# One-hot tiles of a sort laid out by pairs of steps, so that matmul operands are read 4 bytes apart instead of 32

## The edit

The tiles of a chunk get a layout of 8 pairs of steps (`PAIRS`): the pair outermost, then the row or column, then the two steps of the pair innermost. `coded` has its two halves inside each pair. TensorE now takes step m as `m // 2` and `m % 2`, so its elements are 2 × 2 = 4 bytes apart. `iota16` repeats each number twice instead of 16 times and is read again for every pair; `col16`, `row16` and `turn16` are unchanged and are broadcast over the rows within each pair. The number and size of the DVE, ACT and TensorE instructions of the list stay the same; no wait is added, removed or moved.

```diff
-            iota16 = sbl("sort_iota16", [P, P, PER_CHUNK], F16)
+            PAIRS = PER_CHUNK // 2
+            iota16 = sbl("sort_iota16", [P, P, 2], F16)
...
             hot_slot = sq[:, :, :].rearrange("p t c -> p (t c)").bitcast(F16).rearrange(
-                "p (q r n) -> p q r n", q=2, n=PER_CHUNK)
+                "p (q m r n) -> p q m r n", q=2, m=PAIRS, n=2)
             hot_col = act_h[:, :, :].rearrange("p n c -> p (n c)").bitcast(F16)[:, 0:2 * COLS0 * PER_CHUNK].rearrange(
-                "p (q c n) -> p q c n", q=2, n=PER_CHUNK)
+                "p (q m c n) -> p q m c n", q=2, m=PAIRS, n=2)
             coded = hid[:, :, :, :].rearrange("p q n c -> p q (n c)").bitcast(F16)[:, :, 0:2 * COLS0 * PER_CHUNK].rearrange(
-                "p q (w c n) -> p q w c n", w=2, n=PER_CHUNK)
+                "p q (m w c n) -> p q m w c n", m=PAIRS, w=2, n=2)
...
-                    nc.scalar.copy(iota16[:, :, :], iota.unsqueeze(2).broadcast_to((P, P, PER_CHUNK)))
+                    nc.scalar.copy(iota16[:, :, :], iota.unsqueeze(2).broadcast_to((P, P, 2)))
...
-                        nc.scalar.activation(coded[:, n % 2, 0, :, :], hot_col[:, n % 2, :, :], ACT.Copy,
+                        nc.scalar.activation(coded[:, n % 2, :, 0, :, :], hot_col[:, n % 2, :, :, :], ACT.Copy,
                                              scale=pcol).then_inc(coded_row, 1)
...
                     def of_chunk(v, n, rows):
-                        return v[:, n * PER_CHUNK:(n + 1) * PER_CHUNK].unsqueeze(1).broadcast_to((P, rows, PER_CHUNK))
+                        return v[:, n * PER_CHUNK:(n + 1) * PER_CHUNK].rearrange(
+                            "p (m n) -> p m n", n=2).unsqueeze(2).broadcast_to((P, PAIRS, rows, 2))
+
+                    def every_pair(rows):
+                        return iota16[:, 0:rows, :].unsqueeze(1).broadcast_to((P, PAIRS, rows, 2))
...
-                        nc.vector.tensor_tensor(hot_col[:, n % 2, :, :], iota16[:, 0:COLS0, :], of_chunk(col16, n, COLS0),
+                        nc.vector.tensor_tensor(hot_col[:, n % 2, :, :, :], every_pair(COLS0), of_chunk(col16, n, COLS0),
                                                 ALU.is_equal).then_inc(s_hot, 1)
-                        nc.vector.tensor_tensor(hot_slot[:, n % 2, :, :], iota16[:, :, :], of_chunk(row16, n, P),
+                        nc.vector.tensor_tensor(hot_slot[:, n % 2, :, :, :], every_pair(P), of_chunk(row16, n, P),
                                                 ALU.is_equal)
...
-                        nc.vector.tensor_tensor(coded[:, n % 2, 1, :, :], hot_col[:, n % 2, :, :], of_chunk(turn16, n, COLS0),
+                        nc.vector.tensor_tensor(coded[:, n % 2, :, 1, :, :], hot_col[:, n % 2, :, :, :], of_chunk(turn16, n, COLS0),
                                                 ALU.mult).then_inc(coded_turn, 1)
...
-                            last = nc.tensor.matmul(ps[:, LIST, 0:2 * COLS0], hot_slot[:, n % 2, :, m],
-                                                    coded[:, n % 2, :, :, m].rearrange("p w c -> p (w c)"),
+                            last = nc.tensor.matmul(ps[:, LIST, 0:2 * COLS0], hot_slot[:, n % 2, m // 2, :, m % 2],
+                                                    coded[:, n % 2, m // 2, :, :, m % 2].rearrange("p w c -> p (w c)"),
```

## What the kernel has to compute

```python
def _L0_ffn_ref(x, router_w, w1, w2, w3):
    flat = x.reshape(-1, C)
    probs = jax.nn.softmax(flat @ router_w.T, axis=-1)
    topk_probs, topk_idx = jax.lax.top_k(probs, TOP_K)
    topk_probs = topk_probs / (jnp.sum(topk_probs, axis=-1, keepdims=True) + 1e-09)
    onehot = jax.nn.one_hot(topk_idx, N_EXPERTS, dtype=flat.dtype)
    gates = jnp.einsum('nk,nke->ne', topk_probs, onehot)
    h1 = jnp.einsum('nc,ehc->neh', flat, w1)
    h3 = jnp.einsum('nc,ehc->neh', flat, w3)
    h = jax.nn.silu(h1) * h3
    y = jnp.einsum('neh,ech->nec', h, w2)
    return jnp.einsum('ne,nec->nc', gates, y).reshape(B, T, C)
```

## Where the time went without the edit

| | us |
|---|---|
| median of 3 runs | 1077.66 |
| lowest and highest | 1077.41 and 1083.38 |
| the profiled execution | 1081.72 |
| its span, first to last instruction | 1079.9 |
| mean granted TensorE clock | 0.88 |

### One profiled run, no edit

The page is one execution under the profiler, slowest core; times in us unless marked ns, Lnnn a source line. Parts: engine busy times, 40 slices in busy tenths (PEclk is TensorE's granted clock), DMA queues, the critical chain, the costliest instruction groups (busy, mean ns, idle before and its releaser), DMA issues. The chain is left out here.

```text
span 1079.9 us, 21175 instructions
## 1 busy us (share of the span) xinstructions
PE 873.9 (81%) x6842; PEld 586.4 (54%) x6842; DVE 706.0 (65%) x1796; ACT 631.0 (58%) x1289; POOL 303.5 (28%) x337
## 2 busy tenths in 40 slices
PE   4992498999999528498988848995868999958497
PEld 2772247999999518366666634443543444425232
DVE  7795746654444276688888867887685545445775
ACT  4662124654444246688888836885756777746353
POOL 3156107777777532300000020112230001025100
PEclk9896569999999855599999978998887999979699
DMA  4001703310100210011111000001000000000000
GB/s 132 2 1 39 133 16 99 95 36 20 26 22 19 69 36 18 22 51 39 58 39 58 30 20 1 2 1 34 27 1 2 0 0 0 1 22 1 2 1 39
DMA packets 25272, 32.71 MB, mean 30 GB/s; under 512 B 11582, under 2 KB 14665, under 8 KB 24814
## 3 DMA queue, kind: packets, MB, share of 16 engines
q1 hardware_dynamic: 20206, 27.50, 9.1%
q0 software_dynamic: 4992, 4.22, 1.6%
HBM read 19.31 MB, written 4.91 MB: 22 GB/s over the span
## 5 line engine op out<-in xcount | busy, mean ns | idle before, releaser
L1824 DVE SCALAR_TENSOR_TENSOR routed_hid_stage<-ps,routed_act_stage 128x512 f32<-128x512 f32 (+1 forms) x117 | 70.5, 603 | 98.4 <-ACT routed_act_stage L1601 97.1
L1601 ACT ACTIVATE routed_act_stage<-ps 128x512 f32<-128x512 f32 x117 | 69.9, 598 | 86.4 <-PE ps L1909 86.4
L1919 PE MATMUL ps<-w_sb,routed_hid_stage 128*128 x936 | 117.7, 269 | 0.0
L1152 ACT ACTIVATE hid_stage<-ps,b_col_sb 128x512 f32<-128x512 f32 x192 | 116.2, 696 | 0.3 <-PE ps L1103 0.2
L1909 PE MATMUL ps<-routed_x_stage,w_sb 128*128 128x256 f16 x858 | 113.5, 273 | 2.1 <-DVE routed_hid_stage L1824 1.2
L1919 PEld LDWEIGHTS ps<-w_sb,routed_hid_stage 128*128 128x128 f32 x936 | 113.6, 192 | 1.4
L412 POOL TENSOR_TENSOR st_sb<-st_sb,neg_half_sb 128x4 f32 (+1 forms) x32 | 37.5, 1173 | 250.8 <-DVE st_sb L407 250.8
L1657 POOL DMA_INDIRECT routed_got_stage<-expert_rows,take_stage x78 | 82.5, 1058 | 73.7 <-DVE give_stage L1795 50.1
L1103 PE MATMUL ps<-x_sb,w_sb 128*128 (+1 forms) x384 | 96.1, 395 | 3.5 <-ACT hid_stage L1152 3.5
L1117 PE MATMUL ps<-hid_stage,w_sb 128*64 128x512 f32 x384 | 93.9, 608 | 1.3 <-DVE gated_stage L1184 1.3
L1909 PEld LDWEIGHTS ps<-routed_x_stage,w_sb 128*128 x858 | 83.4, 103 | 10.6 <-issue 2.6
(11 more groups left out here) (395 smaller groups left out, 1872.2 us busy)
## 6 DMA issues: line engine op xcount, KB each, us to landing
w_stage_sb<-f_w SPq DMA_DIRECT2D x32, 176.0 KB
x_sb<-w_sb SPq DMA_DIRECT2D x16, 256.0 KB, 2.4
rt_sb<-vals_stage SPq DMA_DIRECT2D x16, 256.0 KB, 2.3
rel_bias_sb<-bias_bands SPq DMA_DIRECT2D x16, 128.0 KB
w_stage_sb<-f_w SPq DMA_DIRECT2D x14, 128.0 KB, 3.0
w_sb<-f_w SPq DMA_DIRECT2D x1, 1536.0 KB
routed_got_stage<-expert_rows,take_stage POOLq DMA_INDIRECT x78, 2.5
expert_out<-routed_rows_stage,give_stage POOLq DMA_INDIRECT x78, 2.2
```

The costliest lines, as they stand in the source:

```text
L1152: nc.scalar.activation(hid[:, n % RING, :], ps[:, n % BATCH, :], func, bias=b1_col[:, b:b + 1], scale=UNSCALE).then_inc(h_act, 1)
L1601: nc.scalar.activation(act_h[:, n, :], ps[:, H1 + (q + n) % 2, :], ACT.Silu, scale=UNSCALE).then_inc(h_act, 1)
L1824: last = nc.vector.scalar_tensor_tensor(hid[:, q % 2, n, 0:full], ps[:, H3 + (q + n) % 2, 0:full], UNSCALE, act_h[:, n, 0:full], ALU.mult, ...
L1919: last = nc.tensor.matmul(ps[:, Y + q % 2, h * C:(h + 1) * C], hid[:, q % 2, n, a * BLK + h * P:a * BLK + (h + 1) * P], w2[:, bass.ds(e * ...
```

## On the chip

Faster: a run takes 1.2% less time than it did.

| us | before | changed | ratio, 95% interval |
|---|---|---|---|
| medians taken together (4 runs each) | 1079.57 | 1067.8 | 0.9882, 0.9845 to 0.9919 |
| medians of the repetition (9 and 5 runs) | 1081.62 | 1068.9 | 0.9884, 0.9864 to 0.9904 |
| profiled execution | 1081.72 | 1068.35 | |
| its span | 1079.9 | 1066.6 | |

The prediction was 1066.2 us with a range of 1063.5 to 1071.5.

The account below looks back on a forecast made before the run. TensorE's reading of columns 32 bytes apart was taken to bound the list. The list's 12.2 us less and 0.7 lost to the clock made −11.5, from 1077.66 to 1066.2 us, range 1063.5 to 1071.5.

Parts of the forecast that it names:

- The bound before: In the list, TensorE sets the time from 137.5 to 158.7 us, through reading columns 32 bytes apart.
- The step of a product: In the list's products, the step falls from 0.288 us to 0.065, or 0.130 at the f32 price.
- The rival at one element at a time: DVE's list tiles lose pairing: 5.0 us a chunk, a gain of only 2.5 us, 1075.2 us in all; chance 0.06.
- ACT and the table: ACT's tile ahead of the products and the smaller copy of the table of steps are hidden: counted zero.
- The list: DVE sets the pace at 2.58 us a chunk; the read comes at 146.50 us instead of 158.66, 12.2 less.
- What follows the first gather: First gather near 149.3 us; the stage's end stays a fixed time behind it, GpSimd without waits.
- The clock term: At the experts' start, TensorE idles 2 us and may get the half clock: 0 to 1.5 us lost, 0.7 taken.
- The sum: List gain and clock loss together: −11.5 us, profiled execution from 1081.72 to 1070.2 us.
- The level: Whole kernel: median of the runs shown is 4.06 us below the profiled one, so the forecast starts from 1077.66.
- Half clock inside the list: Clock falls at 141.8 us, read at 147.9: gain 10.8 us, 1067 to 1070 us with the experts' start; chance 0.15.
- No gain from the distance: The list's products get no faster because distance isn't what slows them: 1077.7 us; chance 0.06.
- slower: In the list, DVE pays for each run of 2: chunks of 9.8 us, kernel 17 us more, 1094; chance 0.03.

Follow-up runs that it names:

- the repetition: The changed kernel run again with no edit, beside the kernel before: 1068.9 us against 1081.62, ratio 0.9884 (0.9864 to 0.9904).

## Review

### Why the prediction was right, point by point

**The bound before.** Right: the reading of the moving operand 32 bytes apart set the list's time. With that operand alone put back, 0.462 us a product and 23.56 us of list return.

**The step of a product.** The lower bound, 0.065 us, was taken and 0.071 measured (0.130 was the upper one). The f32 price of 0.83 ns a column does come from something other than the distance of 4 bytes, as the prediction supposed: f16 at that distance costs 0.45. The step named both operands; the runs show that the weights have a small part in it, 0.1 to 0.4 us of the list.

**DVE.** Right: 2.57 to 2.58 us a chunk, tiles of 0.81, 1.22 and 0.80 us. The rival at one element at a time had the right price (4.94 measured at 2 bytes, 5.0 worked out) and the wrong condition here; a pair is enough.

**ACT and the table.** Right: its tile 1.34 us; the table's copy, 0.39 us in place of 1.88, moved nothing.

**The list.** Read worked out for 146.50, found at 146.61: 12.05 us earlier where 12.16 were said. The missing 0.1 us is the last group, 1.29 us where 15 × 0.065 + 0.065 + 0.165 gave 1.21, and 0.03 around it, since the list started at 134.75 and not 134.71.

**What follows the first gather.** Right: gather at 149.39 (149.3 said), 208.09 us to the last scatter against 208.28, GpSimd without a wait above 0.3 us.

**The clock term.** The stretch came, its cost didn't. TensorE idled from 151.7 to 153.8 us and a half-clock stretch followed, as worked out, but the term of 0.7 us (0 to 1.5) measured nothing: the last copy lies 205.38 us behind the first gather, before 205.53. Its six us at the half clock stood in no row (3.5 came), and the quarter in which TensorE idles is 1.42 of 4.00 us in the earlier trace rows, more than a third. But the size of the stretch was not what failed: without the spare matmuls behind the list it was 5.9 us, and still cost nothing that the rows show. What the estimate left out, by the rows, is that at this place TensorE doesn't set the time: the next weights' load does (no run moved that load by itself). ACT's L1473 waits 1.44 us for it at 158.63, 9.24 us behind the first gather, and in the kernel before it waits too, 9.05 behind:

```profile
170.50 0.79 ACT L1473 ACTIVATE w_sb<-w_stage_sb 128x704 f16<-128x704 f32 x1 [1.76 <-DMA w_stage_sb<-f_w]
```

(timeline, kernel before). Work slowed ahead of that wait fills idle time. Runs where the half clock came later, over dense work (34 spare matmuls, none between the chunks, 16 bytes), had the last copy 1.3 to 3.0 us late, of which the clock took about half the stretch's length, and the late load 1.2 with 34 spare matmuls.

**The sum.** Said −11.5, of which −12.2 the list and +0.7 the clock; found −12.06 and 0. That 11.5 lies so near the 11.8 us between the medians does not speak for the clock term, since single times of a kernel differ by more than 0.7. The profiled executions differ by 13.4 us, since 1.2 us more came from later stages. That isn't a gain of the change: the stretch up to the first L1117, 264.92 us in the profile before, took 263.57 and 263.80 in the two runs whose list was as slow as before (moving operand at 32 bytes; 16 bytes).

**The level.** The prediction took off 4.06 us for the median of the three runs shown. The median of before turned out 1.9 us higher with four runs, and 3.96 higher in the repetition, so that 1066.2 lies 1.6 below 1067.8. The ratio worked out, 1066.2 / 1077.66 = 0.9894, lies within both intervals.

**The rivals.** Half clock inside the list: not in the changed kernel, clock 1.00 from 137.5 to 146.4. It does come without the spare pairs, and then on the last chunk. No gain from the distance, and slower: neither.

### What to carry to other kernels

Divide a group's length by its columns before you call TensorE busy: 1.85 ns a column, at either level of the clock, where unit-stride rows have 0.42 at the full and 0.83 at the half clock, meant that reading, not the array, was the bound. Nearly all of it was the moving operand's distance. Of all layouts the pair is where the two engines meet: the smallest run with which DVE still makes two f16 elements at a time, and the largest distance of those tried at which TensorE reads at close to its full rate. A stretch at the half clock cost by what it fell on, so look for the wait that ends last behind it before you price it, or fill a gap to avoid it.

### What the runs showed of the hardware

- **The price of the moving operand's distance in f16 goes by the 16 bytes touched.** Per column: 0.45 ns at 4 bytes, 0.90 at 8, 1.81 at 16, 1.85 at 32. That is 1.8 ns for each 16 bytes touched, 4, 2, 1 and 1 of its elements being used, and at 32 bytes it is the same at either level of the clock. At 8 and 16 bytes the weights had the same distance, but weights at 32 bytes alone gave a step of 0.078 us, far below the 0.141 and 0.282 there. The rule of the Trainium skill weighed in the prediction ("SBUF — State Buffer", section "Door 1: The DMA port swizzle"), at least two hits on a line for the full rate, gives the full rate at 8 bytes, two elements a line. The measurement decides: 0.322 us a product there, against 0.231 with four.
- **Weights 32 bytes apart cost little.** A load takes 0.147 us and not 0.097, but 16 of them in a row took 1.28 us, 0.08 each: they overlap each other and the products. With the moving operand at 32 bytes too, they cost 0.39 us of the list.
- **The same loss of clock cost nothing or half its length.** Before the next weights had been converted, 6 to 9.5 us behind the first gather, 3.5 us at the half clock cost nothing, and 5.9 us there, without the spare matmuls behind the list, cost nothing either. Later, over work without gaps (from 12 us behind without the spare pairs between the chunks, from 13.5 with 34 spare matmuls), 3.1 us of it cost 1.4 and 1.5 us.
- **Keeping the full clock at the start of the experts made the stage longer.** With 34 spare matmuls the half clock came later, where it cost, and L1473 had its weights 10.45 and 10.46 us behind the first gather, with 24 only 9.24 and 9.15. Why that load landed later is open: it was issued at the same place, and no run changed it by itself. Why the full clock was lost there at all is open too; with 54 it was kept.
